# The four plain fp32 down pairs of stage one in one block, the metric product in the softmax gap, the weight casts a slot later

### What does this kernel compute?

```python
x = x + 0.5 * ffn(layernorm(x))          # ffn below
x = x + retrieval(layernorm(x))          # scores = (x*qs)(x*ks)^T * decay weights; scores^T-weighted sum of x, * out_scale
x = x + 0.5 * ffn(layernorm(x))          # the same weights again

def ffn(x):                              # x: 256 x 128 on a core
    q, k, v = x @ Wq + bq, x @ Wk + bk, x @ Wv + bv
    x = x + softmax(q @ k.T / sqrt(128)) @ v @ Wo + bo
    gates = softmax(x @ Wg + bg)         # 8 experts
    hmid = relu(x @ W1[e] + b1[e])       # 128 -> 512, each expert
    eout = hmid @ W2[e] + b2[e]          # 512 -> 128
    return x + sum(gates[e] * eout[e])
```

### Which lines change?

The down products of pairs 0 to 3 of stage one, each of which stood behind the up pair four later, all stand behind up pair 3. The metric product and its copy stand in the attention of stage one, in another bank. ScalarE's first weight cast stands behind the first rectifier instead of ahead of it, and the casts that follow move one place back; three of them stand behind the rectifier of pair 3.

```diff
--- before.py
+++ after.py
@@ -60,9 +60,8 @@
 NF = 6
 
 W_HALF = PAIR * P
-CASTS_FIRST = (2, 0)
-CAST_AHEAD_OF_GATES = (2, 1)
-CASTS_AT = {0: ((3, 0),), 1: ((3, 1),), 2: ((4, 0), (4, 1)), 3: ((5, 0),), 4: ((5, 1),),
+CAST_AHEAD_OF_GATES = (2, 0)
+CASTS_AT = {0: ((2, 1),), 1: ((3, 0),), 2: ((3, 1),), 3: ((4, 0), (4, 1), (5, 0)), 4: ((5, 1),),
             5: ((6, 0),), 6: ((6, 1),), 9: ((7, 0),), 10: ((7, 1),)}
 DMA_CASTS = (0, 1)
 DPOW_AT = NPAIR - 1
@@ -163,7 +162,7 @@
         rsc_ps = (up_ps[3][:, 0:P], side[1][:, 0:P], side[0][:, 0:P])
         fold_ps = (down_ps[0][:, 0:P], down_ps[1][:, 0:P])
         context_ps = (up_ps[3][:, 0:P], side[0][:, 0:P])
-        metric_ps = side[0][:, P:2 * P]
+        metric_ps = up_ps[0][:, 0:P]
 
 
         wattn_in, params_in, shapes_in = (sem(n) for n in ("wattn_in", "params_in", "shapes_in"))
@@ -321,6 +320,9 @@
                 for t in range(TL):
                     last = pe.matmul(up_ps[1][:, tile(t)], uT[:, tile(t)], wvo[:, :], start=True, stop=True)
                 last.then_inc(vo_ready, 1)
+                if k == 0:
+                    pe.wait_ge(scaled_center_set, 1)
+                    pe.matmul(metric_ps, center[:, :], scaled_center[:, :], start=True, stop=True).then_inc(metric_ready, 1)
                 fill(FILL["probs"])
 
                 for i in range(TL):
@@ -392,8 +394,6 @@
 
                     if e >= 4:
                         pe.wait_ge(sum_done, (NE - 2) * k + e - 3)
-                    if k == 0 and e == 2:
-                        pe.wait_ge(metric_done, 1)
                     if e == 3:
 
                         pe.wait_ge(gT_done, k + 1)
@@ -479,17 +479,19 @@
             for k in range(PHASES):
                 attention(k)
 
+                if k == 0:
+                    pe.wait_ge(metric_done, 1)
                 up(k, 0)
                 logits(k)
-                if k == 0:
-                    pe.wait_ge(scaled_center_set, 1)
-                    pe.matmul(metric_ps, center[:, :], scaled_center[:, :], start=True, stop=True).then_inc(metric_ready, 1)
                 for p in range(1, NPAIR + LAG):
                     if p < NPAIR:
                         up(k, p)
                     if p == GATES_T_AT[k]:
                         gates_T(k)
-                    if p >= LAG:
+                    if k == 0 and p == WHOLE_UP - 1:
+                        for q in range(WHOLE_UP):
+                            down(k, q)
+                    if p >= LAG + (1 - k) * WHOLE_UP:
                         down(k, p - LAG)
                 fold(k)
                 if k == 0:
@@ -566,8 +568,6 @@
             act.preload_act_table_set("natural_log_exp_and_others")
             for k in range(PHASES):
                 attention(k)
-                if k == 0:
-                    cast_w_hi(*CASTS_FIRST)
                 for p in range(NPAIR):
                     relu(k, p)
                     if k == 0 and p == 0:
@@ -649,6 +649,9 @@
                     dve.reciprocal(rsum[:, k, i:i + 1], esum[:, k, i:i + 1]).then_inc(rsum_done, 1)
                     dve.wait_ge(rsum_done, TL * k + i + 1)
                     dve.tensor_scalar(ex[:, i, :], ex[:, i, :], rsum[:, k, i:i + 1], None, ALU.mult).then_inc(attn_done, 1)
+                if k == 0:
+                    dve.wait_ge(metric_ready, 1)
+                    dve.tensor_copy(metric[:, :], metric_ps).then_inc(metric_done, 1)
                 for i in range(TL):
                     dve.wait_ge(a_ready, TL * k + i + 1)
                     if i == 0:
@@ -665,9 +668,7 @@
                 dve.wait_ge(x2T_done, 1)
                 dve.tensor_tensor(facc[:, :], zF[:, :], x2T[:, :], ALU.add).then_inc(facc_set, 1)
 
-            def retrieval_scales():
-                dve.wait_ge(metric_ready, 1)
-                dve.tensor_copy(metric[:, :], metric_ps).then_inc(metric_done, 1)
+            def log_of_decay():
                 dve.wait_ge(log_one_done, 1)
                 dve.wait_ge(low_logit_done, 1)
                 dve.tensor_tensor(log_decay, low_logit, log_one, ALU.subtract).then_inc(log_decay_done, 1)
@@ -800,7 +801,7 @@
                     gate_sum(k)
                     gate_norm(k)
                     residual()
-                    retrieval_scales()
+                    log_of_decay()
                 for p in range(NPAIR):
                     if k and p == 0:
                         gate_sum(k)
```

### Where does the old version spend its time?

One profiled execution on the slowest core, in us unless ns is written; L12 is line 12 of the kernel. 1 busy time (PEld: TensorE's weight loads), 2 busy tenths in 40 slices (PEclk: granted clock), 3 DMA queues, 4 the chain that ended last, 5 costly groups with the idle time before them and its releaser, 6 DMA issues.

```text
span 78.7 us, 1593 instructions; the slowest of 8 cores (78.0 to 78.7 us)
## 1 busy us (share of the span) xinstructions
PE 74.1 (94%) x549; PEld 70.1 (89%) x549; DVE 53.4 (68%) x144; ACT 52.7 (67%) x131; POOL 27.5 (35%) x37
## 2 busy tenths in 40 slices
PE   3999999999999999999999699999999999999970
PEld 3989989989999999998989489799999999999950
DVE  1244755692198696999598457277757789999850
ACT  1531474899999999998051246349999998997000
POOL 3034100799999967089991300000000000000000
PEclk9999999999999999999999999999999999999999
DMA  0969999996018969800000000000007910000001
GB/s 2 160 219 173 294 283 335 279 379 233 4 29 179 310 238 191 300 35 0 0 0 0 0 0 0 0 0 8 0 4 169 333 40 0 0 0 0 4 0 67
DMA packets 2919, 8.40 MB, mean 107 GB/s; under 512 B 464, under 2 KB 864, under 8 KB 2912
## 3 DMA queue, kind: packets, MB, share of 16 engines
q1 hardware_dynamic: 2336, 7.16, 32.3%
q0 software_dynamic: 288, 1.05, 5.0%
q10 hardware_dynamic: 288, 0.09, 0.6%
HBM read 8.16 MB, written 0.15 MB: 106 GB/s over the span
## 4 chain that ended last, share of the span: by engine, by line
PE 53%; POOL 25%; DMA 9%; DVE 3%; issue 3%; ACT 2%; POOLq 1%
POOL wlo L844 21%; DMA whi<-experts 9%; PE up_ps L284 7%; PE up_ps L368 5%; PE down_ps L417 5%; PE up_ps L374 5%; PE down_ps L418 4%; PE down_ps L421 4%; PE up_ps L369 4%; PE up_ps L355 3%; PE down_ps L316 2%; PE down_ps L329 1%; PE down_ps L302 1%; POOL dmask L874 1%; PE down_ps L337 1%
## 5 line engine op out<-in xcount | busy, mean ns | idle before, releaser
L844 POOL TENSOR_TENSOR wlo<-wraw,whi 128x512 fp32r<-128x512 f32 (+1 forms) x16 | 19.8, 1274 | 9.4 <-DVE zlo L662 5.8
L546 ACT ACTIVATE hF<-up_ps,pcol 128x256 f32<-128x256 f32 x42 | 17.3, 473 | 2.8 <-PE up_ps L355 2.6
L368 PE MATMUL up_ps<-zhi,wlo 128*128 128x256 f32 x54 | 16.1, 298 | 0.0
L374 PE MATMUL up_ps<-zlo,whi 128*128 128x256 f32 x54 | 15.1, 280 | 0.0
L369 PE MATMUL up_ps<-zhi,whi 128*128 128x256 f32 x54 | 15.1, 279 | 0.0
L417 PE MATMUL down_ps<-hhi,wlo 128*128 128x256 f32 x52 | 14.7, 283 | 0.0
L421 PE MATMUL down_ps<-hlo,whi 128*128 128x256 f32 x52 | 14.7, 282 | 0.0
L418 PE MATMUL down_ps<-hhi,whi 128*128 128x256 f32 x52 | 14.6, 281 | 0.0
L687 DVE TENSOR_TENSOR hlo<-hF,hhi 128x512 fp32r<-128x512 f32 x15 | 10.3, 689 | 2.9 <-ACT hhi L553 2.5
L284 PE MATMUL up_ps<-zeros 128*128 128x256 f32 x55 | 10.6, 339 | 1.2 <-DVE zeros L780 1.2
L368 PEld LDWEIGHTS up_ps<-zhi,wlo 128*128 128x128 f32 x54 | 10.2, 188 | 0.1
(11 more groups left out here) (134 smaller groups left out, 119.2 us busy)
## 6 DMA issues: line engine op xcount, KB each, us to landing
wraw<-experts SPq DMA_DIRECT2D x8, 512.0 KB, 11.1
gbc<-gate_rows SPq DMA_DIRECT2D x4, 512.0 KB, 6.0
whi<-experts POOLq DMA_DIRECT2D x2, 512.0 KB, 7.0
shp<-decay_shapes SPq DMA_DIRECT2D x1, 384.0 KB, 7.2
wattn<-attn_weights SPq DMA_DIRECT2D x1, 260.0 KB, 4.8
out_rows<-xs SPq DMA_DIRECT2D x1, 128.0 KB, 1.7
xs<-x_rows ACTq DMA_DIRECT2D x1, 64.0 KB, 2.7
xs<-x_rows SPq DMA_DIRECT2D x1, 64.0 KB, 2.5
```

The source lines that it names most:

```text
L368: pe.matmul(dst, w1lo[:, e, tile(d)], zhi[:, :], start=True, stop=False)
L374: last = pe.matmul(pair_bank(k, p)[:, i * SEQ:(i + 1) * SEQ], w1hi[:, e, tile(d)], zlo[:, :], start=False, stop=True)
L546: act.activation(h, up, ACT.Relu, bias=pcol[:, COL_B1 + n:COL_B1 + n + 1]).then_inc(relu_done, 1)
L844: pool.tensor_tensor(wlo[:, e, n, cols], wraw[:, e, n, cols], whi[:, e, n, cols].bitcast(F32), ALU.subtract).then_inc((w1lo_done, w2lo_don ...
```

### How fast was the old version?

| | |
|---|---|
| median of 3 runs | 80.95 us (80.23 to 82.38) |
| profiled execution, its own time | 80.44 us |
| its span, slowest core (core 1) | 78.7 us; all cores 78.0 to 78.7 us |
| granted TensorE clock | 1.0 on every core |
| busy: PE / DVE / ACT / POOL | 74.1 / 53.4 / 52.7 / 27.5 us |
| chain that ended last | PE 53%, POOL 25%, DMA 9% of the span |

### What was expected?

The prediction took ScalarE's path and GpSimd's path, meeting at the retrieval, as the bound: the later about +1.0 us, less 0.1 for the metric and something for spread, so 80.95 + 0.7 = 81.6 us, range 80.5 to 82.8.

### Faster or slower?

Change in run time: +1.1%.

The changed kernel takes 81.47 us in the median of 10 runs (81.22 to 83.35), the kernel before 80.67 us (79.97 to 82.38). The ratio is 1.0114, 95% interval 1.0081 to 1.0146: slower by 0.92 us (0.65 to 1.18; the ratio times the 80.67 us), which counts as within 2%.

A forecast was written before the change was run, and what follows sets the result against it.

The forecast's parts named there:

- That ScalarE, and not TensorE at 94% busy, decides when stage one ends: End of stage one: ScalarE has no idle time from the first rectifier; the last product follows ScalarE's and VectorE's split.
- Rectifier of pair 4 at about 21.4 us: Stage one: up pair 4 behind four plain down pairs ends near 21.3 us; its rectifier starts about 21.4, not 20.51.
- The delay is carried to the end of the stage: ScalarE in stage one, without slack, carries the 0.9 us from pair 4's rectifier to the end of the stage.
- Regrouping saves TensorE little: TensorE in stage one: down and up blocks already alternate every 1.54 us without a hole, about 0.86 us being down.
- The metric product in the softmax gap gives back 0.2 of its 0.3 us, and 0.1 us is won: Stage one's attention: leaving the logits frees 0.3 us, pushing the eight filler products gives back 0.2; 0.1 us off the total.
- GpSimd on the path, late by 0.5 to 1.3 us: GpSimd's weight splits, in the chain to the retrieval: first split 1.3 us late, DMA cast may win some back.
- The cast inside ScalarE's full stretch costs 0.5 us: ScalarE in stage one: the cast at 12.74 us leaves idle time for the full stretch, costing about 0.5 us.
- a deduction for the spread of the times before: In the total: an unsized something taken off, because the profiled execution before took 80.44 us against 80.95.

### Why was the prediction right, and which of its steps were not?

**The main cause.** The kernel became slower by 0.92 us (ratio 1.0114, 1.0081 to 1.0146) because the four plain down pairs were put ahead of up pair 4. They take 3.46 us of TensorE. In that time ScalarE runs out of work and starts the rectifier of pair 4 at 7.42 us behind its first one instead of 6.47 (7.41 to 7.44 on the eight cores, and 6.46 to 6.49 on seven of the eight before, 6.70 on one). ScalarE has no idle time between there and the end of stage one to absorb it. Two runs show it from both sides: with the same block one place later, behind up pair 4, that distance is 6.87 us and the kernel takes 1.0064 (1.0034 to 1.0094) of the time before; with one 0.59 us cast taken from ScalarE behind that point and given to VectorE, the stage behind it shortens by 0.74 us and the kernel is back at 1.0016 (0.9978 to 1.0054). The place of the block does not account for all: the other 0.4 us of the 0.95 stay when it is put right, and are those of the moved weight casts, which alone bring the distance to 6.86 us. They count only then, since the rectifier waits for the later of the two, ScalarE's own casts and up pair 4.

**That ScalarE, and not TensorE at 94% busy, decides when stage one ends: right, with VectorE behind it.** The prediction read it from an unbroken row of instructions and from a last product that came behind the split. The share of busy time would have said the opposite. With only the weight casts moved, the rectifier of pair 4 came 0.39 us later and TensorE caught up nothing of it (16.80 us from there to the last down block, as before). The last 6.7 us before the last down block are VectorE's, not ScalarE's: in the changed kernel VectorE works without idle time from its subtraction of pair 10 on, and starts the last one 0.24 us after ScalarE's cast for it has ended. It hands ScalarE's delay on, because ScalarE's cast of pair 10 sets when this row begins.

**Rectifier of pair 4 at about 21.4 us: right.** It was 21.41. The sum was the end of the plain ups (17.1; 17.2 measured), the four downs (3.4; 3.46 measured), and one up pair (0.7; 0.71 measured). The prediction's terms make 21.2 us and not the 21.3 it wrote; the measured ones make 21.4.

**The delay is carried to the end of the stage: right.** The distance from that rectifier to the last down block went from 16.80 to 16.89 us, with nothing caught up.

**Regrouping saves TensorE little: right.** A down pair in the block takes 3.46 / 4 = 0.87 us; the prediction had 0.86 for one that alternates with up pairs.

**The metric product in the softmax gap gives back 0.2 of its 0.3 us, and 0.1 us is won: right for TensorE, wrong for the total.** On TensorE up pair 1 comes 0.16 us sooner (14.15 - 8.92 against 14.51 - 9.12 us behind VectorE's first row maximum). But the first rectifier comes 0.14 us later, since the filler products behind it end later, and the rectifier of pair 4 keeps its distance from that one (6.46 us with the metric product moved alone). On the path that counts it is a loss of about 0.15 us where the prediction took off 0.1. The timed runs of that kernel were too scattered to show it.

**GpSimd on the path, late by 0.5 to 1.3 us: late as forecast, but not on the path.** This step took the chain of waits at its word, that the mask and the total wait for GpSimd's splits. In the changed kernel the last splits do start 0.9 us later, counted from the first rectifier in the median of the cores, and that counts for nothing. From the last down block to the first transpose of stage two every core of the eight kernels measured takes 7.42 us (7.41 to 7.43), whether GpSimd's last splits begin 6.8 or 3.6 us ahead of that block. In the kernel before, the chain of waits runs over GpSimd's splits on two of the eight cores (1, the slowest, and 6) and over TensorE on the other six. Even on core 1, where GpSimd's total is ready 0.86 us later behind the last down block than on core 0, that stretch is 7.42 us. On core 0 of the same execution GpSimd's timeline has:

```profile
36.63 1.01 POOL L874 TENSOR_TENSOR dmask<-dpow,shp 128x384 f32<-128x384 f32 x1 [0.84 <-ACT dpow L587]
38.34 0.87 POOL L877 TENSOR_TENSOR total<-facc,end_gated 128x128 f32<-128x128 f32 x2 [0.70 <-DVE end_gated L742]
```

There GpSimd waited for the others, twice. A look at a second core would have taken the path out of the sum. The sum survived by luck: it took the larger of two paths that the prediction held to be about equal, and the other one was real.

**The cast inside ScalarE's full stretch costs 0.5 us: too large, and the wrong sign in company.** It did not enter the sum. Moved alone, the casts cost 0.39 us of the distance between the rectifiers, and 1.0032 (1.0002 to 1.0061) in time. With the downs grouped they save: the changed kernel with its casts put back takes 1.0164 (1.0121 to 1.0207), against 1.0114, and the distance is 7.74 us against 7.42. The intervals of the two ratios overlap; the distance is the firmer evidence. The step overlooked that the last down of the block needs the rectifier of pair 3, and that the old order has two casts ahead of that rectifier. The grouping alone thus costs +1.4 us (1.0178, 1.0125 to 1.0231), and the moved casts take about 0.3 us of that back. The parts don't add: 1.4 for the grouping and 0.3 for the casts alone would be 1.7, the two with the metric product are 0.92.

The forecast of 81.6 us stood 0.1 us from the measured 81.47, and that closeness is luck. It added 0.7 us to a time before of 80.95 us, which was 80.67 in the median of more runs, and the change measured is 0.92 us. The 0.7 came out of one right path (0.9 us, 0.95 measured), one path that was not there, 0.1 us taken off for the metric product that was a loss, and a deduction for the spread of the times before.

### What carries over to other kernels?

Before work is grouped on the busiest engine, ask which product of that engine the next engine is waiting for, and keep that one ahead of the group: here one up pair ahead of the block or behind it was 0.55 us. Engines at two thirds of the span that work without a gap one behind the other to the end of a stage, here ScalarE and then VectorE, set its end as surely as one at 94%, and what the first loses at the start is not got back. A chain of waits is that of one core in one execution; a stretch that takes the same time on all cores while its supposed cause moves by microseconds does not depend on it.

### What did the runs show of the hardware?

The weight cast by DMA, issued by GpSimd as two transfers of 512 KB, took 7.0 us from issue to landing on the slowest core before and 5.9 us on that of the changed kernel, where it was issued 1.2 us later and the gate rows and the decay shapes 0.8 us sooner, so that they overlap less. The cores of one run differ by more than that, or as much: they lie between 4.5 and 7.0 us before and between 4.5 and 5.9 us after. In the median of the cores the four kernels with the early cast have 5.4 to 5.8 us and the four with the late one 5.0 to 5.4. Why the cores differ is open. The Trainium skill (DMA: Bandwidth & Descriptors, "Issuing engines are not separate DMA queues") says that transfers started by different engines run on the same DMA engines and interleave. The trace agrees as far as transfers that overlap less land a little sooner; no run here isolates it. The same page ("Anatomy of one DMA — SWDGE (gpsimd) path") has a fit of 2.0 us and bytes over 436 GB/s for such a transfer; an estimate from it is 3.2 us for one of 512 KB. The 4.2 to 7.3 us on the cores of the eight kernels are of two in flight beside other loads, and they decide.

One thing stays open. In the kernels before and after, VectorE's subtraction of pair 10 starts 0.5 us after the cast that it waits for has ended (before: 29.55 + 0.59 = 30.14 and 30.63; after: 30.52 + 0.59 = 31.11 and 31.62). In the run with the cast of pair 7 on VectorE it starts after 0.14 us (30.82 and 30.96), where VectorE came to it without idle time. Together with the 0.6 us that ScalarE saves, this shorter wait is how that run gained more than the 0.5 us expected. What the wait is made of is not shown: the chain of waits has 0.45 us of "issue" in its place. It was not tried further.
